# Output projection of an attention layer: two turns of four products become four turns of two

### What is the reference?

```python
xn = layernorm(x)                                  # x: (8, 512, 256)
scores = q @ k.T / sqrt(16)                        # 16 heads of width 16, per batch 512 x 512
out = softmax(scores) @ v                          # (8, 512, 256)
attn = out @ Wo.T + bo                             # the output projection
return x + attn + moe(xn)                          # 8 experts, top 2 of each token
```

### Which lines change?

WO0 and WO1 (four products and one add of 512 columns each, after steps 4 and 6 of unit 1) become WO0 to WO3 (two products and one add of 256 columns each, after steps 4 and 6 of units 1 and 2). The ring of a batch has 78 entries where it had 76; `if len(RING_BANK) % RING == 1` then no longer sets the last entry to bank 1. On the queue the store of the batch before goes behind `max_of_next(2)`, and the load of x comes right behind the store, ahead of `next_stack(2)`. At the end of the kernel four banks, adds and stores take the place of two.

```diff
--- before.py
+++ after.py
@@ -53,11 +53,11 @@
 PLAN = {
     (0, 1): ["MT"], (0, 2): ["OT"], (0, 4): ["NT0"], (0, 6): ["NT1"],
     (1, 1): ["MT"], (1, 2): ["OT"], (1, 4): ["WO0"], (1, 6): ["WO1"],
-    (2, 1): ["MT"], (2, 2): ["OT"],
+    (2, 1): ["MT"], (2, 2): ["OT"], (2, 4): ["WO2"], (2, 6): ["WO3"],
     (3, 1): ["MT"], (3, 2): ["OT"],
 }
-EPI = ["OT", "NT0", "NT1", "WO0", "WO1"]
-LAST_BATCH = {"NT0", "NT1", "WO0", "WO1"}
+EPI = ["OT", "NT0", "NT1", "WO0", "WO1", "WO2", "WO3"]
+LAST_BATCH = {"NT0", "NT1", "WO0", "WO1", "WO2", "WO3"}
 RING = 3
 
 
@@ -234,7 +234,8 @@
 
         gu_ps, dn_ps, xt_ps, ht_ps = s_ps[:, 0:2, :], s_ps[:, 2:4, :], st_ps[:, 0:2, :], [o_ps, misc]
 
-        epi_banks = {"OT": misc, "NT0": s_ps[:, 0, :], "NT1": s_ps[:, 1, :], "WO0": s_ps[:, 2, :], "WO1": s_ps[:, 3, :]}
+        epi_banks = {"OT": misc, "NT0": s_ps[:, 0, :], "NT1": s_ps[:, 1, :], "WO0": s_ps[:, 2, :], "WO1": s_ps[:, 3, :],
+                     "WO2": st_ps[:, 0, :], "WO3": st_ps[:, 1, :]}
 
         def bank_of(kind, g, name):
 
@@ -499,7 +500,7 @@
                 sp.dma_start(res, rows_of(x, d)).then_inc(res_in, 16)
 
             def store_out(d):
-                sp.wait_ge(wo_free, 2 * d + 2)
+                sp.wait_ge(wo_free, TT * d + TT)
                 if not isinstance(d, int):
                     settle(sp)
                 sp.dma_start(rows_of(out, d), res).then_inc(res_out, 16)
@@ -531,22 +532,19 @@
                 max_of_next(1)
                 if kind != "last":
                     next_stack(1)
+                max_of_next(2)
                 if kind != "first":
                     store_out(b - 1)
-                max_of_next(2)
+                    load_res(b)
                 if kind != "last":
                     next_stack(2)
-                    if kind != "first":
-                        load_res(b)
                     max_of_next(3)
-                elif kind != "first":
-                    load_res(b)
 
             batches(sp, attention)
-            for n in range(2):
-                sp.wait_ge(wo_free, 2 * (B - 1) + n + 1)
-                sp.dma_start(rows_of(out, B - 1)[:, 2 * n:2 * n + 2, :], res[:, 2 * n:2 * n + 2, :]).then_inc(res_out, 16)
-            sp.wait_ge(res_out, 16 * (B - 1 + 2))
+            for t in range(TT):
+                sp.wait_ge(wo_free, TT * (B - 1) + t + 1)
+                sp.dma_start(rows_of(out, B - 1)[:, t, :], res[:, t, :]).then_inc(res_out, 16)
+            sp.wait_ge(res_out, 16 * (B - 1 + TT))
 
 
         @block.tensor
@@ -640,8 +638,8 @@
                     pe.wait_ge(ot_free, u)
                 elif name in ("NT0", "NT1"):
                     pe.wait_ge(nt_free, 2 * b + (int(name[2]) - 1 - 2 * back))
-                elif name in ("WO0", "WO1"):
-                    pe.wait_ge(wo_free, 2 * b + (int(name[2]) - 1 - 2 * back))
+                elif name in ("WO0", "WO1", "WO2", "WO3"):
+                    pe.wait_ge(wo_free, TT * b + (int(name[2]) + 1 - TT - TT * back))
                 else:
                     wait_if(pe, exp_done, NS * G * b + (NS * (g - G * back) + name + 1))
 
@@ -667,13 +665,11 @@
                         last = pe.transpose(bank[:, P * t:P * t + P], on[:, t, P * k:P * k + P], ident)
                     last.then_inc(nt_full, 1)
                 else:
-                    n = int(name[2])
-                    if n == 0:
+                    t = int(name[2])
+                    if t == 0:
                         pe.wait_ge(nt_free, 2 * B if kind == "epi" else 2 * b)
-                    for t in (2 * n, 2 * n + 1):
-                        for k in range(CC):
-                            last = pe.matmul(bank[:, C * (t % 2):C * (t % 2) + C], onT[:, k, P * t:P * t + P], wo_s[:, k, :],
-                                             start=(k == 0), stop=(k == CC - 1))
+                    for k in range(CC):
+                        last = pe.matmul(bank[:, 0:C], onT[:, k, P * t:P * t + P], wo_s[:, k, :], start=(k == 0), stop=(k == CC - 1))
                     last.then_inc(wo_full, 1)
 
             def score_pair(v, g, k):
@@ -1151,13 +1147,12 @@
                     dve.tensor_tensor(dst, o4[:, :, :, 0:D], rden[:, :, :, :].to_broadcast([P, TT, HG, D]), ALU.mult)\
                        .then_inc(ot_free, 1)
                 elif name[0:2] == "WO":
-                    n = int(name[2])
+                    t = int(name[2])
                     d = B - 1 if kind == "epi" else b - 1
-                    dve.wait_ge(wo_full, 2 * d + (n + 1))
-                    if n == 0:
+                    dve.wait_ge(wo_full, TT * d + (t + 1))
+                    if t == 0:
                         dve.wait_ge(comb_done, d + 1)
-                    two = res[:, 2 * n:2 * n + 2, :].rearrange("p t c -> p (t c)")
-                    dve.tensor_tensor(two, bank, two, ALU.add).then_inc(wo_free, 1)
+                    dve.tensor_tensor(res[:, t, :], bank[:, 0:C], res[:, t, :], ALU.add).then_inc(wo_free, 1)
 
             def maxima(v, g, k):
                 h = 2 * (k % 2)
```

### Where does the old version spend its time?

How to read it: one execution, slowest core, us unless ns; L and a number is a source line. 1 busy time by engine, 2 the same in 40 slices (tenths; PEclk the granted TensorE clock), 3 DMA queues, 4 the chain that set the end, 5 groups by cost and what they waited for, 6 DMA issues and landing times.

```text
span 841.1 us, 17978 instructions
## 1 busy us (share of the span) xinstructions
PE 733.4 (87%) x4946; PEld 417.4 (50%) x4947; DVE 596.0 (71%) x1241; ACT 421.9 (50%) x881; POOL 248.3 (30%) x309
## 2 busy tenths in 40 slices
PE   4677666654599999999399999999999999999997
PEld 3444333321388888888243344443444444344443
DVE  4684555443477777777277998989899898989941
ACT  2233232311133333333134886768778686877874
POOL 1564454341000000000004540633508163360814
PEclk9798977777599999999755999999999999999999
DMA  7477776775433333333715352464545336354220
GB/s 233 143 232 203 214 223 208 212 213 144 129 96 101 105 106 100 106 106 100 159 45 115 78 152 76 106 146 111 120 126 124 97 101 150 111 124 126 71 71 26
DMA packets 74154, 109.50 MB, mean 130 GB/s; under 512 B 12261, under 2 KB 45191, under 8 KB 74119
## 3 DMA queue, kind: packets, MB, share of 16 engines
q1 hardware_dynamic: 67398, 91.77, 38.6%
q0 software_dynamic: 6144, 16.79, 8.1%
q10 hardware_dynamic: 576, 0.52, 0.3%
HBM read 63.36 MB, written 45.09 MB: 129 GB/s over the span
## 4 chain that ended last, share of the span: by engine, by line
PE 69%; DMA 5%; SPq 3%; DVE 2%; POOL 2%; issue 2%; ACTq 1%; ACT 0%; DVEq 0%; POOLq 0%
PE o_ps L785 18%; PE s_ps L729 17%; PE st_ps L773 15%; PE s_ps L685 7%; PE st_ps L675 3%; DMA xg_scr<-work,pos_b 2%; PE st_ps L660 2%; PE st_ps L713 2%; POOL xg_scr L1239 2%; DMA qk_scr<-stack 1%; SPq L381 1%; PE st_ps L667 1%; PE o_ps L744 1%; PE st_ps L744 1%; DMA xg_scr<-zero_rows 1%
## 5 line engine op out<-in xcount | busy, mean ns | idle before, releaser
L934 ACT ACTIVATE probs<-st_ps 128x512 f32<-128x512 f32 x512 | 278.1, 596 | 121.5 <-PE st_ps L773 116.8
L1165 DVE TENSOR_REDUCE nmax<-s_ps 128x2 f32<-128x1024 f32 x256 | 312.0, 1225 | 24.2 <-PE s_ps L685 21.7
L785 PE MATMUL o_ps<-probs,v_aug 128*32 128x256 f32 x2048 | 169.5, 404 | 0.2 <-ACT probs L934 0.2
L773 PE MATMUL st_ps<-stack 50*128 50x512 f32 x512 | 145.9, 514 | 1.3 <-issue 0.6
L685 PE MATMUL s_ps<-stack 48*128 48x512 f32 x512 | 119.6, 436 | 12.4 <-issue 8.9
L1259 POOL COPY v_aug<-v_st 128x256 f32<-128x256 f32 x32 | 12.6, 400 | 336.6 <-DMA v_st<-v_scr 228.4
L773 PEld LDWEIGHTS st_ps<-stack 50*128 50x128 f32 x512 | 59.1, 189 | 93.6 <-ACT probs L934 45.0
L729 PE MATMUL s_ps<-wgu_hi,xgT 128*128 x288 | 103.5, 400 | 0.0
L785 PEld LDWEIGHTS o_ps<-probs,v_aug 128*32 128x32 f32 x2048 | 41.0, 109 | 95.6 <-ACT probs L934 52.9
L893 ACT ACTIVATE work<-s_ps 128x256 f32<-128x256 f32 x72 | 27.6, 383 | 115.5 <-PE s_ps L729 115.5
L1239 POOL DMA_INDIRECT xg_scr<-work,pos_b x64 | 64.2, 1003 | 55.1 <-DVE pos_b L1024 35.1
(11 more groups left out here) (144 smaller groups left out, 943.7 us busy)
## 6 DMA issues: line engine op xcount, KB each, us to landing
qk_scr<-stack SPq DMA_DIRECT2D x64, 256.0 KB
stack<-qk_scr SPq DMA_DIRECT2D x128, 128.0 KB, 2.9
work<-xg_scr SPq DMA_DIRECT2D x72, 128.0 KB, 2.0
yg_scr<-work SPq DMA_DIRECT2D x72, 128.0 KB, 1.7
work<-in_x SPq DMA_DIRECT2D x16, 512.0 KB, 4.3
stack<-qk_scr SPq DMA_DIRECT2D x128, 64.0 KB, 3.1
v_scr<-work SPq DMA_DIRECT2D x8, 512.0 KB, 7.1
v_st<-v_scr SPq DMA_DIRECT2D x8, 512.0 KB
```

What stands on the lines that cost most here:

```text
L773: pe.matmul(st_ps[:, RING_BANK[(g, n)], :], stack[rows, g, 1, T * j + P * t:T * j + P * t + P], stack[rows, g, 0, T * j:T * j + T], start= ...
L785: last = pe.matmul(o_ps[32 * j:32 * j + 32, n:n + T // 2], v_aug[:, g, t, j, :], probs[:, t % 2, T * j + n:T * j + n + T // 2], start=(t = ...
L934: act.activation(probs[:, t % 2, T * j:T * j + T], st_ps[:, RING_BANK[(g, n)], :], ACT.Exp, scale=float(D) ** -0.5).then_inc(exp_done, 1)
L1165: dve.tensor_reduce(nmax[:, g % 2, :, k], s_ps[:, h:h + 2, :], X, ALU.max, negate=True).then_inc(max_done, 1)
```

### How fast was the old version?

| what | value |
|---|---|
| median of three runs | 842.95 us (836.02 to 853.83) |
| profiled execution | 842.96 us, span 841.1 us |
| TensorE matmul busy | 733.4 us, 87% |
| VectorE busy | 596.0 us, 71% |
| ScalarE busy | 421.9 us, 50% |
| GpSimd busy | 248.3 us, 30% |
| chain that ended last | PE 69%, DMA 5%, SPq 3%, DVE 2% |

### What did the forecast say?

TensorE was taken to set the attention's pace, with ring and queue on the path. 842.95 - 3.6 (ring) + 10 (waits at unit 0) - 0.5 (tail) gave about 849 us, range 839 to 858.

### What happened to the run time?

Slower: a run takes 1.1% more time than it did.

The changed kernel takes 851.56 us (median of 22 runs, 843.9 to 869.35) beside 843.4 us for the kernel before (22 runs): the ratio is 1.0107, with a 95% interval from 1.0078 to 1.0135, or 9.0 us slower (6.6 to 11.4).

What follows compares the result with a forecast made beforehand.

Steps and rivals of the forecast that it cites:

- The wait: At unit 0 of six middle batches TensorE waits 1.3 to 2.4 us, say 1.7, for the row maxima: 10 us lost.
- The split: Output projection in units 1 and 2: same products, one unit shortens, the other lengthens; VectorE's two extra adds fit idle time.
- The ring: Last score tiles of a batch: with 78 entries the shared bank goes, about 0.5 us in seven batches, 3.6 us gained.
- The tail: End of the kernel: a shorter last add and store, perhaps 0.5 us gained.
- the path: Load of x waits 3.6 us for the store; stack load and last maxima leave the queue later, so unit 0 waits.

### Why was the prediction right, and where it was off?

**The main cause.** The time went where the prediction saw it: the store of the output stands in the queue ahead of the load of x, and the load of x ahead of the next stack of queries and keys and of the row maxima that the first unit of the next batch needs. Since the load of x waits for the store to land, the queue stands still for 2.9 us, the maxima leave it 10.2 us after the store, and 1.2 us later TensorE is ready for the next batch. TensorE can start only 1.6 to 2.0 us after they have left (2.5 at one boundary, where the stack landed last), so it waits at each batch boundary, 0.35 to 1.24 us, 4.3 us in six batches. With nothing but the load of x put behind the stack again, the kernel took 0.9965 of the time before (0.9926 to 1.0004) instead of 1.0107, no wait was left, and the six middle batches fell from 302.2 to 294.9 us. The wait for the store is only part of it: with the order unchanged but a quarter of x loaded, the queue stood still as long, and the waits fell from 4.3 to 1.7 us; the 512 KB of x ahead of the stack and the maxima delay their landing.

**The sum.** Forecast were 849 us, 6 us slower, within 2%; measured were 851.56 us and 9.0 us slower. By the trace the middle batches lost 6.8 us, which is about 4.3 us of waits, 2.7 us behind one fall of the clock (0.8 in one unit, 14.04 against 12.12 us in the next), and 2.2 us for the turns, less 2.8 us from the ring; 0.4 us is left over. What the measured 9.0 us hold beyond these 6.8 one trace of each kernel cannot tell.

**The wait was mis-sized, 1.7 us for 0.72 on average.** Two terms share this. The prediction let the queue stand still for 3.6 us, the landing of the store before the change, and so saw the maxima leave 0.7 us ahead of the next batch's start; the queue stood still for 2.9 us, and they left 1.2 us ahead at five of six boundaries (0.6 at the first). For their landing 2 to 3.1 us were taken from the smallest stack loads, of which no row showed one as short as 2; TensorE started 1.9 us after they left, on average. The Trainium skill, "SBUF — State Buffer", section "The DMA setup-cost knee", puts the fixed cost of any transfer at roughly 2 us. Here TensorE started 2.2 to 2.6 us after the issue of the last maxima began where it waited for them in the changed kernel, a little above that.

**The split was not free.** The prediction said that four short turns of the output projection are the same products as two long ones, and it gave the split no cost on TensorE. A long turn held it for 1.92 us, a short one for 1.06, so that four cost 0.4 us more a batch than two. The two units that hold them took 14.77 + 10.96 us before and 13.05 + 13.04 after: 0.36 us a batch, 2.2 us in six. This term was missing.

**The ring was right.** With 76 entries in the ring of PSUM banks the last score tile of a batch shares a bank with the last but two, and the prediction gave 0.5 us a batch for its going. The last unit of a middle batch takes 11.43 us with 76 entries and, where nothing waits, 10.97 with 78: 0.46 us, and 0.43 in the first batch. Not foreseen was that the first batch, which leaves the two new places empty, lost 0.8 us by them.

**The tail gained nothing.** The forecast was 0.5 us. From the last OT transposes to the end of the span it was 10.17 us before and 10.19 after. The last add is shorter (0.42 us for 0.69), but from its end to the end of the span it took 2.7 us with the smaller store where it had taken 2.4.

**What the forecast did not see** is that more can be lost behind a wait. Behind one wait of 1.16 us the granted clock fell to 0.50, the lower of its two levels, 1.2 GHz, and 2.7 us more were lost. The Trainium skill, "TensorE: Matmul & The Clock Gate", Part 1, describes a gate with these two levels, set by how busy TensorE has been; the rows agree on the levels. A wait of 1.17 us at another boundary of the same execution had no such fall behind it, while the clock stays at 1.00 through the middle batches in the two traces without a wait. That the wait made the clock fall is likely, but not shown.

**How close it came is partly luck.** The wait was forecast 5.7 us too large in six batches, and the split and the clock, 4.9 us together, were missing; the two nearly cancelled, and the path was right.

### What carries over to other kernels?

A queue that issues in program order hands a wait on to all that stands behind it. Before moving a store and a load that reuses the same buffer, look at which transfers come next in the queue and how long before their use they leave it; put those with the least slack ahead of whatever has to wait for a landing, as here by moving one load: 7.3 us in the six traced batches, and 1.0107 against 0.9965 of the time before. And two short turns cost more on TensorE than one long one, here 0.2 us (2 x 1.06 against 1.92), though no product is added.

### What did the runs show of the hardware?

- A store of 512 KB landed 2.7 us after its issue began and held the queue for 2.9 us. TensorE started 1.35 to 1.72 us after 4 KB transfers had left the queue with 128 KB of x ahead of the stack in it, and 1.60 to 1.96 us with 512 KB; with these the stack's last load landed after 5.57 us at one boundary.
- The granted clock fell from 1.00 to 0.50 about 1.6 us after a wait of 1.16 us and cost 2.7 us; a wait of 1.17 us in the same execution had no such fall. With the last turns one step later, six waits of 1.6 to 2.8 us had one fall, at the first and longest; the next unit took 14.18 us instead of 12.1.
- A turn of half the products took 1.06 us where half of the long one would be 0.96.
